# Two program blocks made one, the second layer's scores issued for two heads at a time, and work shifted between four engines

## The chip, the cores and the metric

The kernel runs on all 8 cores of one Trainium2 chip, one batch element per core, with no traffic between the cores. The time is the device time of the slowest core in microseconds. Names of engines: TensorE (PE; its weight loads PEld), VectorE (DVE), ScalarE (ACT), GpSimd (POOL), SyncE (SP), which here issues every DMA.

## The reference

Two layers of gated cross attention, each followed by a feed-forward part, for 100 query rows of width 512 against 722 context rows. Layer 0: softmax attention with 16 heads of 32, then a feed-forward part with weights quantised to -1, 0, 1. Layer 1: attention whose temperature per head comes from a small network fed with three statistics of the head's scores, then a mixture of 8 experts in which each expert picks 24 of the 100 rows by its own column of gate probabilities.

```python
x = x + tanh(g_xattn[0]) * attention0(layernorm(x), ctx)
x = x + tanh(g_ffn[0]) * bit_linear_ffn(layernorm(x))        # inner width 2048
# layer 1: scores -> mean, max, variance of the softmax -> 3-64-64-1 network -> temperature
x = x + tanh(g_xattn[1]) * attention1(layernorm(x), ctx, temperature)
aff = softmax(layernorm(x) @ gate_w.T)                       # 100 x 8
for e in range(8):                                           # top 24 rows of column e
    h = silu(xe @ w_gate[e].T) * (xe @ w_up[e].T)            # inner width 2048
    y[rows_e] += aff[rows_e, e] * (h @ w_down[e].T)
out = x + tanh(g_ffn[1]) * y
```

## The kernel before

The program has two blocks. `trunk_stage` holds both attentions and the first feed-forward part, `mixture_stage` the experts. At the end of a block all engines meet at a barrier (L89).

**The ring.** All large weights come in pieces of 1 MB (128 x 2048 f32) into 24 slots of on-chip memory. The experts have 96 pieces: for each of 32 pairs a gate, an up and a down piece, in the order `ORDER`. Piece n lies in slot `MOE_SLOTS[n % 24]`. Most slots are first used by the trunk, so a piece can be loaded only when what lay there is no longer read: SyncE issues the loads in program order, each behind its wait. In the trunk (L431 to L454) it issues pieces 0 to 18: piece 0 before the query weights of layer 1, pieces 1 and 2 behind them, pieces 3 to 7 after attention 0, 8 to 12 after the feed-forward part, 13 to 18 once all keys and values are computed (`kv_mm`, `NUNITS`). The second block begins with the gate matrix `gwT` (16 KB) and pieces 19 to 23; each later piece waits until TensorE has used the one 24 before it (L1124 to L1126).

**The trunk.** Keys and values of both layers are 28 units of 12 matmuls each, K0, V0, K1, V1; TensorE fills its waits with them (`unit(u, first, end)`). Attention 0 is done in 8 rounds (`Turned.scores`, `exponentials`, `weigh`), one quarter of the heads in two rounds; after the last `weigh` come the first half of unit V1, the division on VectorE, and the projection.

**The scores of layer 1** (L641 to L671). Sixteen heads; each head's 100 x 722 scores are two matmuls of 361 columns with 32 rows of contraction, into two of the eight PSUM banks, so four heads (`SETS`) are in flight. VectorE takes each head's maximum (L1023), ScalarE the exponential with its sum (L823), and the sum of squares is taken on ScalarE for every third head (L817) and else on VectorE (L1013). TensorE waits for the exponential of head h - 4 before it writes head h. Between heads 2 and 3 TensorE does the query projection of the other three quarters. VectorE also prepares the small network's operands (L1029 to L1040). Behind head 15 TensorE does the last value unit (`LAST_VALUES`), the transposes of the maxima, and the small network, with filler matmuls (`keep_busy`, L132) between its steps.

**The mixture.** After the statistics of the rows, TensorE has 18 fillers, transposes the rows (L1160), multiplies with the gate matrix (L1166); then top-24 selection on VectorE, the gathering product (L1181), and the first expert product (L1197).

## Time and profile before

| | us |
|---|---|
| median of the 2 runs | 455.62 (452.39 to 458.85) |
| the profiled execution | 456.42 |
| its span, slowest core (core 0) | 454.5 |
| spans of the eight cores | 441.7 to 454.5 |

| engine | busy us of core 0's span | share |
|---|---|---|
| TensorE, matmuls | 391.8 | 86% |
| TensorE, weight loads | 236.4 | 52% |
| VectorE | 156.8 | 34% |
| ScalarE | 153.9 | 34% |
| GpSimd | 7.6 | 2% |
| DMA queue of SyncE | 124.2 MB | 79.4% of 16 engines |

The profile is one execution. Busy shares are means over stages: the two layers end near 200 us, where the mixture begins. In the second half the DMA engines have no gap; in the first half they rest in several places. A busy TensorE is not one at its peak, since a matmul at the lower granted clock counts as busy for twice as long.

### The profile page before, as it was taken

The numbers are of one execution on the slowest core, as the hardware profiler recorded it, in microseconds if no ns is written. First come the engines' busy times: TensorE is split into PE (matmuls) and PEld (weight loads), VectorE is DVE, ScalarE is ACT, GpSimd is POOL, SyncE is SP. The second block draws the span as 40 slices with busy tenths as digits, with TensorE's granted clock in tenths as the row PEclk, the third lists the DMA queues.
The fourth block names the chain that finished last, engine by engine and source line by source line (L and its number), as shares of the span: only waits on it lengthen the run. The fifth ranks groups of instructions, "written<-read, shape, count | busy, mean of one in ns | idle before, by whom it ended". The sixth has DMA issues, their size and how long they took to land.

```text
span 454.5 us, 7692 instructions; the slowest of 8 cores (441.7 to 454.5 us)
## 1 busy us (share of the span) xinstructions
PE 391.8 (86%) x3270; PEld 236.4 (52%) x3270; DVE 156.8 (34%) x293; ACT 153.9 (34%) x250; POOL 7.6 (2%) x30
## 2 busy tenths in 40 slices
PE   2999989949987997868899999967778969878796
PEld 2986668837555555546554645433233424244263
DVE  2447896647747962233221112101000010000102
ACT  3385676863755764332211222101001001010100
POOL 2000000010010000010000000000000000000000
PEclk9999999997998579999999999967855675675856
DMA  7997561882999029209799999999999999999990
GB/s 192 278 346 260 185 227 58 280 242 97 330 344 392 34 68 397 96 6 394 256 319 352 343 340 348 345 348 324 340 337 331 358 350 342 337 330 340 332 355 18
DMA packets 20475, 124.69 MB, mean 274 GB/s; under 512 B 3110, under 2 KB 4470, under 8 KB 5850
## 3 DMA queue, kind: packets, MB, share of 16 engines
q1 hardware_dynamic: 20442, 124.20, 79.4%
q8 instruction: 26, 0.43, 0.4%
q14 instruction: 7, 0.06, 0.1%
HBM read 123.99 MB, written 0.20 MB: 273 GB/s over the span
## 4 chain that ended last, share of the span: by engine, by line
DMA 29%; PE 24%; DVE 1%; ACT 0%; issue 0%; SPq 0%
DMA ring<-in_moe_gate 22%; PE moe_fb L1220 8%; PE moe_gu L1197 7%; DMA ring<-in_moe_down 7%; PE moe_yb L1197 2%; PE moe_ob L1256 2%; PE moe_ob L135 1%; PE moe_rb L1197 1%; PE moe_rb L1247 1%; PE moe_gu L1247 1%; PE moe_gu L1181 0%; PE moe_fb L1280 0%; DVE KT L1350 0%; PE moe_yb L1166 0%; PE moe_fb L1189 0%
## 5 line engine op out<-in xcount | busy, mean ns | idle before, releaser
L1197 PE MATMUL moe_gu<-ring,V 128*32 128x512 f32 x512 | 82.9, 728 | 13.9 <-DMA ring<-in_moe_gate 12.8
L1220 PEld LDWEIGHTS moe_fb<-both,KT 128*128 128x128 f32 x512 | 73.5, 228 | 34.7 <-issue 32.8
L1372 DVE COPY KT<-moe_gu 128x512 f32<-128x512 f32 x32 | 22.1, 691 | 193.9 <-PE moe_gu L1197 193.9
L1220 PE MATMUL moe_fb<-both,KT 128*128 128x24 f32 x512 | 76.6, 301 | 0.5 <-ACT KT L1305 0.5
L1305 ACT COPY KT<-moe_gu 128x512 f32<-128x512 f32 x32 | 18.6, 586 | 112.4 <-PE moe_gu L1197 112.4
L505 PE MATMUL trunk_big<-w,ctxT 128*128 128x512 f32 (+1 forms) x144 | 41.7, 439 | 0.0
L1197 PEld LDWEIGHTS moe_gu<-ring,V 128*32 128x32 f32 x512 | 12.8, 118 | 46.9 <-issue 40.6
L505 PEld LDWEIGHTS trunk_big<-w,ctxT 128*128 128x128 f32 (+1 forms) x144 | 27.6, 199 | 11.9 <-issue 5.4
L1311 ACT ACTIVATE sg<-moe_fb 128x96 f32<-128x96 f32 x32 | 8.0, 250 | 60.9 <-PE moe_fb L1220 60.9
L1197 PE MATMUL moe_yb<-ring,hT 128*32 128x512 f32 x128 | 21.3, 743 | 7.9 <-DMA ring<-in_moe_down 7.8
L260 ACT ACTIVATE work<-trunk_big 128x1200 f32<-128x1200 f32 x16 | 18.7, 1171 | 22.2 <-PE trunk_big L252 22.2
L529 PE MATMUL trunk_big<-ctxT,w 128*128 128x362 f32 x96 | 17.5, 347 | 8.9 <-ACT ctxT L690 8.9
L529 PEld LDWEIGHTS trunk_big<-ctxT,w 128*128 128x128 f32 x96 | 17.2, 204 | 8.9 <-issue 8.9
L724 ACT ACTIVATE tern<-ring,neg_round 128x2048 fp8e4<-128x2048 f32 x10 | 20.0, 1998 | 4.0 <-DVE ring L879 4.0
L651 PE MATMUL trunk_big<-KT,QM 32*100 32x361 f32 x64 | 18.0, 678 | 3.5 <-ACT work L823 1.9
L1197 PE MATMUL moe_rb<-ring,hT 128*32 128x512 f32 x96 | 17.0, 788 | 4.2 <-DMA ring<-in_moe_down 3.2
L502 PE MATMUL trunk_big<-ctxT,w 128*128 128x362 f32 (+1 forms) x96 | 18.9, 339 | 0.0
L285 DVE RECIPROCAL rden<-trunk_big 128x100 f32<-128x100 f32 x8 | 6.2, 781 | 30.7 <-PE trunk_big L277 30.7
L823 ACT ACTIVATE work<-trunk_big,tops 100x722 f32<-100x722 f32 x16 | 13.6, 856 | 9.0 <-DVE tops L1023 9.0
L277 PE MATMUL trunk_big<-work,ones 128*32 128x100 f32 (+1 forms) x384 | 12.4, 253 | 4.9 <-issue 4.9
L502 PEld LDWEIGHTS trunk_big<-ctxT,w 128*128 128x128 f32 x96 | 15.6, 188 | 2.0 <-DVE w L846 0.5
L1197 PEld LDWEIGHTS moe_yb<-ring,hT 128*32 128x32 f32 x128 | 4.1, 122 | 22.3 <-issue 20.3
(207 smaller groups left out, 432.1 us busy)
## 6 DMA issues: line engine op xcount, KB each, us to landing
ring<-in_moe_gate SPq DMA_DIRECT2D x32, 1024.0 KB, 31.6
ring<-in_moe_up SPq DMA_DIRECT2D x32, 1024.0 KB, 32.2
ring<-in_moe_down SPq DMA_DIRECT2D x31, 1024.0 KB, 32.1
ring<-in_ffn SPq DMA_DIRECT2D x12, 1024.0 KB, 9.3
ring<-in_kv SPq DMA_DIRECT2D x3, 1024.0 KB, 15.2
ring<-in_wq SPq DMA_DIRECT2D x2, 1024.0 KB, 9.8
ring<-in_wo SPq DMA_DIRECT2D x2, 1024.0 KB, 12.4
ring<-in_ctx SPq DMA_DIRECT2D x4, 361.0 KB, 8.1
```

The lines of the kernel that those rows point to most:

```text
L260: self.nc.scalar.activation(self.S.ET[:, n % 2].rearrange("p g t q -> p g (t q)"), self.banks[:, :, 0:CHUNKS * NQ], ACT.Exp).then_inc(self ...
L277: last = nc.tensor.matmul(bank[g * DH:(g + 1) * DH, at:at + NQ], w, S.ET[0:SIZES[j], n % 2, g, t, :], start=(j == 0 and of_head), stop=(j ...
L502: last = nc.tensor.matmul(bank[:, 0:cols.stop - cols.start], w[:, sw, i * D + o * P:i * D + (o + 1) * P], ctxT[:, sc, i, cols], start=star ...
L505: last = nc.tensor.matmul(bank[0:SIZES[g], :], ctxT[:, sc, i, g * P:g * P + SIZES[g]], w[:, sw, i * D:(i + 1) * D], start=start, stop=stop)
L529: last = nc.tensor.matmul(unit_bank(u)[:, 0:cols.stop - cols.start], W[0][:, sw, i * D + o * P:i * D + (o + 1) * P], ctxT[:, sc, i, cols], ...
L651: last = nc.tensor.matmul(head_banks(h)[0:NQ, half, 0:KHALF], S.QM[r:r + DH, c, 0, :], KT1[r:r + DH, c, half * KHALF:(half + 1) * KHALF], ...
L724: nc.scalar.activation(tern[:, n, k, :], piece("f", 4 * n + k), ACT.Sign, bias=S.neg_round[:], saturate=False).then_inc(tern_ready, 1)
L823: nc.scalar.activation(S.junk[0:NQ, n % NE_BUF, :].rearrange("p (s k) -> p s k", s=2), head_banks(n)[0:NQ, :, 0:KHALF], ACT.Exp, bias=S.to ...
L1197: last = nc.tensor.matmul(bank[t * ST:(t + 1) * ST, :], operand(t), w[:, t * BANK:(t + 1) * BANK], start=start, stop=stop)
L1220: last = nc.tensor.matmul(fb[:, p % 2, at:at + CAP], parts[:, 2 * (p % 2) + k, t * P:(t + 1) * P], both[:], start=True, stop=True)
L1305: nc.scalar.copy(parts[:, 2 * (p % 2), :], gu[:, 2 * p % 3, :]).then_inc(gate_out, 1)
L1372: nc.vector.tensor_copy(parts[:, 2 * (p % 2) + 1, :], gu[:, (2 * p + 1) % 3, :]).then_inc(up_out, 1)
```

## The change

- **One block.** `mixture_stage` becomes `mixture`, whose five functions are called at the ends of the trunk's engine programs. Its PSUM tiles are parts of the trunk's `big`. SyncE waits for the second output bias and GpSimd for `y_mm`, before their parts begin. The 18 fillers become 3 at the trunk's end and 6.
- **Loads.** Pieces 0 to 2 are issued after attention 0's last weighing instead of around the query weights. Pieces 19 and 20 are issued after attention 1's last weighing, piece 21 after its projection, all before the gate matrix; 22 and 23 come behind it.
- **Attention 0.** The first half of unit V1 is done ahead of the last weighing, two more matmuls ahead of the last projection.
- **Scores of layer 1.** Heads 0 and 1, and from 4 on each pair of heads, are issued together, first both first halves, then both second halves, with one wait for the later head's banks. Behind heads 0 to 2 come the projection and the whole last value unit, in bank 6, which head 3 needs; head 3 waits for its copy. Two fillers are placed before the transposes.
- **Engines.** ScalarE squares every second head. Six of the network's operand operations go to GpSimd, as do the sum of the key sums; VectorE keeps the query sums.

The diff, cut and without changes of indentation:

```diff
-MOE_SLOTS = [6, 0, 1, *AFTER_FIRST, 4, 3, *AFTER_FFN, *AFTER_VALUES, 5, 2, *AFTER_SECOND, *AT_TOP]
-NSLOT, TRUNK_PIECES = len(MOE_SLOTS), 19
+MOE_SLOTS = [6, 0, 1, *AFTER_FIRST, 4, 3, *AFTER_FFN, *AFTER_VALUES, 5, *AFTER_SECOND, 2, *AT_TOP]
+NSLOT, TRUNK_PIECES = len(MOE_SLOTS), 22
-        mb, tops1 = big[:, 5, :], big[:, 6, :]
-        SQUARES_ACT = [h for h in range(NH) if h % 3 == 2]
+        mb, tops1, ones_bank = big[:, 5, :], big[:, 1, :], big[:, 4, :]
+        SQUARES_ACT = [h for h in range(NH) if h % 2 == 1]
         def unit_bank(u):
-            return big[:, u if u < V0 else 0 if u == LAST_VALUES else 6 + u % 2, :]
+            return big[:, u if u < V0 else 6 if u == LAST_VALUES else 6 + u % 2, :]
+        experts = mixture(nc, S, A, out, Mem(nc, ctx, "moe"), big, T1.y_mm, Q.bias_added)
 # SyncE
-                expert_pieces(0, 1)
                 load("wq", 1)
-                expert_pieces(1, 3)
                 sp.wait_ge(T0.pv_mm, DC * ROUNDS)
+                expert_pieces(0, 3)
                 sp.wait_ge(Q.bias_added, 1)
...
-                expert_pieces(18, TRUNK_PIECES)
+                expert_pieces(18, 19)
+                sp.wait_ge(T1.pv_mm, DC * ROUNDS)
+                expert_pieces(19, 21, own_slots=False)
+                sp.wait_ge(T1.y_mm, 1)
+                expert_pieces(21, TRUNK_PIECES, own_slots=False)
                 for sem_in, count in ((mlp_in, 96), arrived("wo", 1)):
                     sp.wait_ge(sem_in, count)
+                experts.sync(sp)
 # GpSimd
                 Q.add_output_bias(pool, 0)
+                pool.wait_ge(k_act, len(FIRST_KEYS_ACT) + V1 - K1)
+                nc.gpsimd.tensor_tensor(S.ksum1[:], S.ksum[:, :, 0], S.ksum[:, :, 1], ALU.add).then_inc(pool_own, 1)
+                pool.wait_ge(mlp_in, 16 * 6)
+                for j, f in enumerate((1.0 / (NQ * NK), -1.0 / NQ, 1.0 / NQ)):
+                    nc.gpsimd.tensor_scalar(S.w1_scaled[:, j, :], S.w1_all[:, :, j], f, None, ALU.mult).then_inc(mlp_ready, 1)
+                nc.gpsimd.tensor_copy(S.w3_all[:], S.w3_col[:].broadcast_to([DM, P])).then_inc(mlp_ready, 1)
                 Q.add_output_bias(pool, 1)
+                pool.wait_ge(qsum_ready, 1)
+                nc.gpsimd.tensor_tensor(S.qk4[:], S.qsum[:], S.ksum1[:], ALU.mult).then_inc(pool_own, 1)
+                nc.gpsimd.tensor_tensor(S.qk_heads[:], ...).then_inc(mlp_ready, 1)
+                experts.gpsimd(pool)
 # TensorE
-                        if u == LAST_VALUES:
-                            pe.wait_ge(first_exp, NH - SETS + 1)
-                        else:
-                            pe.wait_ge(*unit_left(u - 2))
+                        pe.wait_ge(*unit_left(u - 1 if u == LAST_VALUES else u - 2))
...
+                    if n == DC * ROUNDS - 1:
+                        unit(V1, 0, UNIT_MM // 2)
                     T0.weigh(pe, n)
-                unit(V1, 0, UNIT_MM // 2)
+                unit(V1, UNIT_MM // 2, 8)
                 T0.project(pe, DC - 1)
-                unit(V1, UNIT_MM // 2)
+                unit(V1, 8)
...
-                for h in range(NH):
-                    c, r = h // HPC, DH * (h % HPC)
-                    if h == 3:
-                        pe.wait_ge(*unit_left(V1 + 3))
-                        Q.project(pe, 1, 1, unit_bank(V1 + 3), piece("wq", 1))
-                        pe.wait_ge(*unit_left(V1 + 4))
-                        pe.wait_ge(Q.q_out, 4)
-                    if h >= SETS:
-                        pe.wait_ge(first_exp, h - SETS + 1)
-                    for half in range(2):
-                        last = nc.tensor.matmul(head_banks(h)[0:NQ, half, 0:KHALF], ...)
-                    last.then_inc(score1_mm, 1)
-                unit(LAST_VALUES, 0, 9)
+                def second_scores(*heads):
+                    if heads[-1] >= SETS:
+                        pe.wait_ge(first_exp, heads[-1] - SETS + 1)
+                    for half in range(2):
+                        for h in heads:
+                            last = nc.tensor.matmul(head_banks(h)[0:NQ, half, 0:KHALF], ...)
+                            if half == 1:
+                                last.then_inc(score1_mm, 1)
+                second_scores(0, 1)
+                second_scores(2)
+                pe.wait_ge(*unit_left(V1 + 3))
+                Q.project(pe, 1, 1, unit_bank(V1 + 3), piece("wq", 1))
+                unit(LAST_VALUES)
+                pe.wait_ge(Q.q_out, 4)
+                pe.wait_ge(v_act, 2 * KC)
+                second_scores(3)
+                for h in range(HPC, NH, 2):
+                    second_scores(h, h + 1)
+                pe.wait_ge(first_exp, NH - 1)
+                keep_busy(nc, S, ones_bank, 2)
                 pe.wait_ge(max1_ready, NH + 1)
-                pe.wait_ge(first_exp, NH)
                 T1.transpose_tops(tops1)
-                unit(LAST_VALUES, 9)
-                pe.wait_ge(mlp_ready, 1)
+                pe.wait_ge(first_exp, NH)
+                pe.wait_ge(mlp_ready, 5)
...
                 T1.project(pe, DC - 1)
+                keep_busy(nc, S, big[:, 0, :], 3)
+                experts.tensor(pe)
 # ScalarE, between the exponentials
+                    if n == 2:
+                        values_out(LAST_VALUES)
...
-                table_of(ACT.Sqrt)
+                table_of(ACT.Sqrt, column=1)
+                experts.scalar(act)
 # VectorE, between the reductions: queries_out(1, 1) behind square(0) of head 2; qsum alone is left of the operands
+                experts.vector(dve)
 # mixture_stage becomes mixture, five functions in the same block; its tiles lie in big
-        gu = ps("gu", [P, 3, BANK])
-        fb = ps("fb", [P, 2, BANK])
-        yb, ob, rb = (ps(n, [P, BANK]) for n in ("yb", "ob", "rb"))
+    gu, yb, fb, rb, ob = big[:, 0:3, :], big[:, 3, :], big[:, 4:6, :], big[:, 6, :], big[:, 7, :]
+    def sync(sp):
+        sp.wait_ge(bias_added, 2)
         sp.dma_start(gwT[:].rearrange("p c e -> p (c e)"), A["gate_w"]).then_inc(gw_in, 16)
...
+    def gpsimd(pool):
+        pool.wait_ge(y_mm, 1)
+    def tensor(pe):
-                keep_busy(nc, S, ob, 18)
+        keep_busy(nc, S, ob, 6)
```

## Rows read from the trace of the kernel before

**Rows 1.** Spans: core, us from first to last instruction, mean granted TensorE clock
```profile
core 0: 454.5 us, clock 0.847
core 1: 441.7 us, clock 0.853
```

**Rows 2.** Core 0, line L1197 (expert products): ns min/median/max, first and last start
```profile
L1197 PE MATMUL moe_gu<-ring,V x512: 589/617/1062, 217.8 to 437.7; 128*32 128x512 f32 x171
```

**Rows 3.** Core 1, the same line
```profile
L1197 PE MATMUL moe_gu<-ring,V x512: 589/617/1062, 206.5 to 423.8; 128*32 128x512 f32 x171
```

**Rows 4.** Windows of core 0: length, each engine's busy us, PEclk, DMA share, GB/s
```profile
105.00:110.00 5.00, 5.00 (x16) 3.22 (x16) 2.60 (x7) 1.27 (x3) 0.00 (x0) 0.76 0.01 5
...
150.00:155.00 5.00, 4.87 (x13) 2.71 (x12) 5.00 (x10) 4.28 (x10) 0.00 (x0) 0.50 0.00 2
...
205.00:210.00 5.00, 4.67 (x25) 3.61 (x23) 0.00 (x0) 0.78 (x3) 0.25 (x2) 0.86 1.01 418
...
410.00:420.00 10.00, 8.40 (x39) 3.65 (x32) 0.85 (x2) 0.58 (x1) 0.00 (x0) 0.50 0.99 340
```

**Rows 5.** Timeline, TensorE, end of attention 0: start, us, what, [idle before <-releaser]
```profile
96.38 0.72 PE L277 MATMUL trunk_big<-work,V 128*32 128x100 f32 x24 [1.51 <-ACT work L260]
...
101.67 0.88 PE L277 MATMUL trunk_big<-work,ones 128*32 128x100 f32 x12 [4.22 <-issue]
102.48 2.93 PE L505 MATMUL trunk_big<-w,ctxT 128*128 128x512 f32 x6
```

**Rows 6.** DMA queues from 98 to 100 us: packets, MB, share of 16 engines
```profile
q8 instruction: 1, 0.02, 3.0%
```

**Rows 7.** Timeline, TensorE: value units, query projection, scores, the network's first product
```profile
120.72 3.81 PE L505 MATMUL trunk_big<-w,ctxT 128*128 128x512 f32 x15
...
137.66 2.92 PE L204 MATMUL trunk_big<-xnT,ring 128*128 128x100 f32 x24
141.64 1.50 PE L651 MATMUL trunk_big<-KT,QM 32*100 32x361 f32 x16 [1.05 <-DVE QM L211]
...
166.09 0.27 PE L664 MATMUL trunk_big<-varr,w_scaled 100*64 100x16 f32 x2
```

**Rows 8.** Timeline, VectorE: reduction of head 3, last square, start of the mixture
```profile
143.10 0.91 DVE L1023 TENSOR_REDUCE tops<-trunk_big 100x1 f32<-100x722 f32 x1 [1.61 <-PE trunk_big L651]
...
163.29 0.91 DVE L1013 CUSTOM_DVE_ANT_0 work<-work 100x722 f32<-100x722 f32 x1 [0.24 <-ACT work L823]
...
202.45 0.69 DVE L148 BATCH_NORM_STATS2 norm_small<-x 100x6 f32<-100x512 f32 x1 [1.53 <-PEq L89]
...
204.02 0.60 DVE L159 TENSOR_SCALAR V<-x,norm_small 100x512 f32<-100x512 f32 x1
```

**Rows 9.** Timeline, GpSimd
```profile
134.03 1.27 POOL L186 TENSOR_TENSOR x<-x,bias_o 100x512 f32<-100x512 f32 x1 [35.51 <-DVE bias_o L179]
```

**Rows 10.** Timeline, ScalarE: an exponential, the square behind it, the table load after the last
```profile
156.43 0.85 ACT L823 ACTIVATE work<-trunk_big,tops 100x722 f32<-100x722 f32 x1
...
157.41 0.80 ACT L817 ACTIVATE work<-work 100x722 f32<-100x722 f32 x1
...
163.27 1.28 ACT L687 ACT_TABLE_LOAD   x1
```

**Rows 11.** Timeline, TensorE's weight loads in the scores of layer 1
```profile
155.81 0.28 PEld L651 LDWEIGHTS trunk_big<-KT,QM 32*100 32x100 f32 x1 [0.32 <-issue]
```

**Rows 12.** Timeline, TensorE, attention of layer 1
```profile
187.55 0.64 PE L252 MATMUL trunk_big<-QMs,KT 32*128 32x100 f32 x13 [1.88 <-issue]
```

**Rows 13.** Timeline, TensorE, start of the mixture: fillers, logits
```profile
202.45 5.93 PE L135 MATMUL moe_ob<-ones 128*128 128x512 f32 x18 [2.37 <-PEq L89]
...
209.31 0.87 PE L1166 MATMUL moe_yb<-gwT,V 128*100 128x8 f32 x8 [0.33 <-ACT V L1292]
```

**Rows 14.** DMA issues: KB each, median us from issue to landing
```profile
b_col<-in_b SPq DMA_DIRECT2D x2, 0.2 KB, 7.3
gwT<-in_gate_w SPq DMA_DIRECT2D x1, 16.0 KB, 2.7
```

More of the change, by code:

```diff
@@ L296, in project, with program @@
             last.then_inc(self.y_mm, 1)
-def trunk_stage(nc, S, A):
+def program(nc, S, A, out):
     with ExitStack() as ctx:
@@ L341, in trunk_stage @@
                              "clip_ready", "inv_ready", "mlp_ready", "tops_out"))
+        qsum_ready = sem("qsum_ready")
         SETS = NE_BUF = 4
-        mb, tops1 = big[:, 5, :], big[:, 6, :]
-        SQUARES_ACT = [h for h in range(NH) if h % 3 == 2]
+        mb, tops1, ones_bank = big[:, 5, :], big[:, 1, :], big[:, 4, :]
+        SQUARES_ACT = [h for h in range(NH) if h % 2 == 1]
         def squared(n):
@@ L479, in _ @@
                 Q.add_output_bias(pool, 0)
-                Q.add_output_bias(pool, 1)
+                pool.wait_ge(k_act, len(FIRST_KEYS_ACT) + V1 - K1)
[4 more added lines that the diff above has]
+                nc.gpsimd.tensor_copy(S.w3_all[:], S.w3_col[:].broadcast_to([DM, P])).then_inc(mlp_ready, 1)
+                Q.add_output_bias(pool, 1)
+                pool.wait_ge(pool_own, 9)
+                pool.wait_ge(qsum_ready, 1)
+                nc.gpsimd.tensor_tensor(S.qk4[:], S.qsum[:], S.ksum1[:], ALU.mult).then_inc(pool_own, 1)
+                pool.wait_ge(pool_own, 10)
+                nc.gpsimd.tensor_tensor(S.qk_heads[:], S.qk4[:].unsqueeze(2).broadcast_to([P, DC, HPC]),
+                                        S.group[:].unsqueeze(1).broadcast_to([P, DC, HPC]), ALU.mult).then_inc(mlp_ready, 1)
+                experts.gpsimd(pool)
             @block.tensor
@@ L640, in _ @@
                 pe.wait_ge(*unit_left(V1 - 1))
-                for h in range(NH):
-                    c, r = h // HPC, DH * (h % HPC)
-                    if h == 3:
-                        pe.wait_ge(*unit_left(V1 + 3))
-                        Q.project(pe, 1, 1, unit_bank(V1 + 3), piece("wq", 1))
-                        pe.wait_ge(*unit_left(V1 + 4))
-                        pe.wait_ge(Q.q_out, 4)
-                    if h >= SETS:
-                        pe.wait_ge(first_exp, h - SETS + 1)
-                    for half in range(2):
-                        last = nc.tensor.matmul(head_banks(h)[0:NQ, half, 0:KHALF], S.QM[r:r + DH, c, 0, :], KT1[r:r + DH, c, half * KHALF:(half + 1) * KHALF],
-                                                start=True, stop=True)
-                    last.then_inc(score1_mm, 1)
@@ L655, in _ @@
-                unit(LAST_VALUES, 0, 9)
+                def second_scores(*heads):
+                    if heads[-1] >= SETS:
+                        pe.wait_ge(first_exp, heads[-1] - SETS + 1)
+                    for half in range(2):
+                        for h in heads:
+                            c, r = h // HPC, DH * (h % HPC)
+                            last = nc.tensor.matmul(head_banks(h)[0:NQ, half, 0:KHALF], S.QM[r:r + DH, c, 0, :], KT1[r:r + DH, c, half * KHALF:(half + 1) * KHALF],
+                                                    start=True, stop=True)
+                            if half == 1:
+                                last.then_inc(score1_mm, 1)
@@ L664, in _ @@
                 nc.tensor.matmul(mb[0:DM, 0:NH], S.w1_scaled[0:NQ, 2, :], S.varr[0:NQ, :], start=False, stop=True).then_inc(h1_mm, 1)
-                keep_busy(nc, S, big[:, 1, :], 2)
+                keep_busy(nc, S, ones_bank, 2)
                 pe.wait_ge(h1_act, 1)
                 nc.tensor.matmul(mb[0:P, 0:NH], S.w2T[:], S.hid1[:], start=True, stop=True).then_inc(h2_mm, 1)
-                keep_busy(nc, S, big[:, 1, :], 2)
+                keep_busy(nc, S, ones_bank, 2)
                 pe.wait_ge(h2_act, 1)
                 nc.tensor.matmul(mb[0:P, 0:NH], S.w3_all[:], S.hid2[:], start=True, stop=True).then_inc(t_mm, 1)
-                keep_busy(nc, S, big[:, 1, :], 9)
+                keep_busy(nc, S, ones_bank, 9)
                 pe.wait_ge(tops_out, 1)
-                pe.wait_ge(v_act, 2 * KC)
                 for n in range(DC * ROUNDS + 1):
@@ L1024, in _ @@
                                             axis=AXY, op=ALU.max, negate=True).then_inc(max1_ready, 1)
-                    if h >= 2 and h - 2 not in SQUARES_ACT:
+                    if h == 2:
+                        square(0)
+                        Q.queries_out(dve, 1, 1, unit_bank(V1 + 3))
+                    if h >= 4 and h - 2 not in SQUARES_ACT:
                         square(h - 2)
@@ L1028, in _ @@
                         dve.wait_ge(Q.q_out, 4)
[L1029 to L1040 removed]
+                        nc.vector.tensor_reduce(S.qsum[:], S.QM[:, :, 0, :], axis=AX, op=ALU.add).then_inc(qsum_ready, 1)
                 dve.wait_ge(max1_ready, NH)
@@ L1475, in flamingo @@
         S.expert_place, S.expert_piece_in, S.load_expert_piece = expert_place, expert_piece_in, load_expert_piece
-        trunk_stage(nc, S, A)
-        mixture_stage(nc, S, A, out)
+        program(nc, S, A, out)
 def kernel(**inputs):
```

570 lines of the change are left out of this document (274 added, 296 removed).

## The prediction

> **What bounds the kernel now.** I read the spans of the cores first [rows 1], then where each core's first expert product starts [rows 2, 3]. Core 0, the slowest, ends at 454.5 us and starts its experts at 217.8; core 1 ends at 441.7 and starts them at 206.5. The distances are 236.7 and 235.2 us, though the starts lie 11 us apart. The windows say why [rows 4]: at 410 to 420 us the 16 DMA engines are 99% busy at 340 GB/s while TensorE runs at half clock and has time to wait. 72 of the 96 expert pieces of 1 MB can be fetched only once the products have freed slots. So the second half is a fixed length behind the first product, and each microsecond before that product counts in full. What follows is core 0's way to it, stage by stage.
>
> **A. The first expert pieces move behind attention 0.** In the last weighing of attention 0 TensorE stands 4.22 us in the middle of 48 equal matmuls, and the profile shows nothing that it waits for [rows 5]. One block of instructions, a packet of queue 8, comes in just then [rows 6], while the query weights and, behind them, expert piece 1 are moved. I read it as an instruction block that is late behind bulk transfers. The clock halves after it: the next six matmuls take 2.93 us [rows 5] where six cost 6 x 0.254 = 1.5 at full clock (15 in 3.81) [rows 7], and the mean of 0.76 for 105 to 110 us [rows 4] puts its return 2.4 us after 105. From 102.5 to 107.4 at half clock costs 2.4 us of work, so up to 4.2 + 2.4 = 6.6 us can come back. The change takes expert pieces 0 and 1 out of that moment, not the query weights. At 418 GB/s [rows 4] 1 MB costs 2.5 us, so 4.2 - 2.5 = 1.7 of the stall goes, and with the rest too short to lose the clock the 2.4 behind it: -4.1; bounds -6.6 and 0.
>
> **B. Six value matmuls ahead of the last weighing.** They fill a wait of 1.51 us for the exponentials [rows 5] with 1.5 us of work, but they need the weights' second half to be split, and if that comes late the weighing does too. +0.5, bounds 0 and +1.5 (all six in the way). Pieces 0 to 2 are issued behind it; piece 2 stood behind ScalarE's sign of an older piece anyway, so the ring is as full as before when it matters.
>
> **C. Scores of layer 1.** VectorE sets the pace here: head 3's reduction starts at 143.10 and the last square ends at 163.29 + 0.91 = 164.2 [rows 8]. The edits take three squares of 0.9 off it and seven small operations of the network's operands. GpSimd did nothing for 35.5 us before its one operation at 134.03, the costliest it has, 1.27 us [rows 9]; seven of those from about 98 us on are done at 107, and the last two, once the query sums are there, near 152; they are needed at 166. So they cost nothing. But ScalarE gets eight squares: two heads cost it 0.85 + 0.98 (start to start, its own square next) + 0.80 = 2.63 us [rows 10]. And head 3 starts later, as its banks are now held by the last value unit, behind the query projection: 137.66 + 2.92 = 140.6 [rows 7], + 12 x 0.254 = 143.6, + a copy (shorter than the exponential's 0.85; 0.6 taken) = 144.2, + 1.5 for the scores [rows 7] = 145.7 instead of 143.1. Exponential and square of head 3, and six pairs: 146.6 + 1.8 + 15.8 = 164.2, no earlier than now. The table load of 1.28 us and its first use follow, so the network starts at 165.7 instead of the 166.4 at which its last operand's matmul ends now [rows 7, 10]: -0.7 at best.
> That needs a TensorE that keeps up. This stage ran at half clock [rows 4], with one weight load every 0.28 + 0.32 = 0.60 us [rows 11]; four of them and the flow of the last make some 2.8 us for a pair. A pair waits for both heads whose banks it takes: 2.8 + 3 x 0.82 on VectorE (reduction, square, reduction; 1.64 apart by two) + 0.98 = 6.3 us for four heads. From 147.5, exponential 3 done, three rounds end at 166.4, the last square at 167.2, the network starts at 168.7: +2.3. The dense value unit that brought the clock back near 165 is gone from there too, and the nine fillers of the network would feel it, for up to 1.3 us. I take +2.5, toward the half-clock end, since the rows show the same matmuls at 0.50 in this stage; bounds -0.7 and +3.6.
> The Trainium skill (TensorE: Matmul & The Clock Gate, "Part 3: Packing small matmuls — row/col tiling") says that matmuls in different groups of 32 rows run at the same time, which speaks for heads side by side. By the rows the old order overlaps already: 16 records, four heads, in 1.50 us [rows 7]. By the page the scores would take a fraction and C would end at its best, -0.7.
>
> **D. Attention of layer 1.** Pieces 13 to 18 waited for the last value unit, which ended just before 166; it now ends near 144, and their 18 us of transfer are over before this attention starts near 171. While they flow now, two stalls of the kind in A stand here, the longer 1.88 us [rows 12]. I take -2.0 for both; bounds -3.8 (twice the longer) and 0.
>
> **E. One block.** VectorE waits 1.53 us at the block's barrier before the statistics, and its normalised rows are there at 204.6 [rows 8]; TensorE's 18 fillers hold it until 202.45 + 5.93 = 208.4 [rows 13]. With nine fillers and no barrier both are ready at 203.1: -5.2. But the gate matrix is late next. It is now issued behind pieces 19, 20 and 21, two of which leave at about 197.8. A 0.2 KB load behind big ones lands after 7.3 us, the gate matrix alone after 2.7 [rows 14]. Transfers begin some 1.4 us after their issue, and 3 MB at 2.5 to 3.1 us each end at 206.7 to 208.5. The logits start at about 207.2 instead of 209.31 [rows 13]: -2.1. Bounds -5.2 (it does not queue) and 0 (the waiting TensorE falls to half clock, and 4 + 9 fillers take 1 to 2 us more). The ring is full earlier than before, which is worth nothing: it waits for the first product.
>
> **Sum.** -4.1 + 0.5 + 2.5 - 2.0 - 2.1 = -5.2 us. The profiled execution took 456.42 (span 454.5); the median shown is 0.8 lower: 455.6 - 5.2 = 450.4.
>
> **Rivals.**
> 1. *All of it arrives*: A -6.6, B 0, C -0.7, D -3, E -4.5, together -14.8: 441. For it: the clock could stay full in C, with the value unit just before the scores, and core 1 is 11 us ahead at the first product in the same program. Against: the query weights stay, the gate matrix queues. Under 446.5 (2%) 9 of these 15 us must come. Chance 0.28.
> 2. *The pair loop costs more than the rest gives*: slower. Its place is C. At 8.1 us a round of four heads instead of 6.3, three rounds lose 5.4 us more and the gain is gone; at 11 us the kernel is 2% slower, 465. For it: half clock and one wait for two heads. Against: VectorE and ScalarE need only 5.3 us a round, and nothing else stands in the loop. 457 to 462. Chance 0.12, a third of it beyond 2%.
> 3. *The stalls are not the transfers' doing*: A and D bring nothing, 450.4 + 6.1 = 456.5. For it: core 1 moves the same pieces and is still 11 us ahead at its first product, so the transfers alone do not decide it. Chance 0.10. The Trainium skill (Runtime: NRT & Kernel Launch, "Instruction fetch mechanics") says that instructions come in blocks of 16 KiB over the sequencer's own DMA queue, mostly hidden. By that rule this rival holds; the trace agrees on the block [rows 6], and against the hiding stand the 4.22 us.
> 4. *The end does not follow the first product*, as the rate falls when all cores load at once: no change, 455. Against it: the two distances above. Chance 0.04.
>
> **Numbers.** The likeliest case has 0.46, and by itself 446 to 454. About 2% is what a measurement of this kernel tells from no change. The range, 441 to 458, leaves out the lower 0.10 of rival 1 and 0.08 of rivals 2 and 3 at the top. Faster by over 2%: 0.30 (rival 1 and the low edge of the likeliest). Slower: 0.05. Within 2%: 0.65.
>
> **What would show it.** A: no idle of over 2 us in the last weighing of attention 0. C: a granted clock of 0.50 in the scores, head 3's reduction some 8 us after the first one where it is 5.4 now (143.10 against the 137.7 of the projection's start), ScalarE and not VectorE busy throughout. D: little DMA in the attention and no stall over 1 us. E: the logits start when the gate matrix lands, some 3 us after the copy of the transposed rows. First product to end: 234 to 238 us on each core. I am wrong if the scores stay at full clock, if the gate matrix lands within 3 us, or if new stalls come up in the scores, where pieces 13 to 18 now flow.

## The result, and the profile after

The changed kernel takes 454.68 us (median of 23 runs) where the kernel before takes 452.82 us beside it on the same chip (median of 22). The ratio is 1.0054, with a 95% interval of 1.003 to 1.0079: a little slower, and within 2%. In a second comparison it is 1.0073 (1.0042 to 1.0104). The ratios leave out executions in which part of the chip ran at a lower granted clock, so they are not quotients of the medians. The forecast was 450.4 us, 5.2 below the median of 455.6 shown for the kernel before.

The spans of the changed kernel (columns as in [rows 1]), and where two of its cores start and end the expert products, which are now line 1213 (as in [rows 2, 3]; the first of the rows is core 7, the second core 0):

```profile
core 0: 443.1 us, clock 0.846
...
core 7: 452.9 us, clock 0.863
```
```profile
L1213 PE MATMUL trunk_big<-ring,V x512: 589/617/1063, 217.5 to 436.8; 128*32 128x512 f32 x171
...
L1213 PE MATMUL trunk_big<-ring,V x512: 589/617/1063, 209.4 to 425.4; 128*32 128x512 f32 x171
```

From the first product to the end core 7, one of the two latest, needs 452.9 - 217.5 = 235.4 us and core 0, the earliest, 233.7; in the kernel before the latest and the earliest core needed 236.7 and 235.2. Nothing was lost there. The latest core starts its experts at 217.5, where core 0 started them at 217.8 before [rows 2]: the slowest core arrives no sooner, though the change took a stall of 4.2 us out of its way. The mean over the eight cores shows where that went. Each row below is one profiled execution, the columns are the lengths of the stages in us, and the last but one is the start of the first product. "Residual" is the addition of an attention's result to x, "network" the small network's product with the variances, and all figures are means over the eight cores:

| Kernel | last weighing to residual 0 | scores to network | network to residual 1 | residual 1 to logits | logits to product | first product at | to the end |
|---|---|---|---|---|---|---|---|
| before | 6.6 | 29.5 | 33.8 | 9.3 | 8.4 | 211.6 | 235.6 |
| changed | 4.1 | 32.1 | 32.6 | 9.9 | 10.4 | 214.6 | 235.5 |
| difference | -2.5 | +2.6 | -1.2 | +0.6 | +2.0 | +3.0 | -0.1 |

The rest of the +3.0 lies outside the table: the last weighing itself starts at 96.9 instead of 95.0 us on the mean, and the stretch from residual 0 to the scores is 0.3 shorter.

TensorE of the changed kernel, core 7, at three places (timeline; columns as in [rows 5]):

```profile
96.02 1.67 PE L521 MATMUL trunk_big<-w,ctxT 128*128 128x512 f32 x6
97.62 0.72 PE L277 MATMUL trunk_big<-work,V 128*32 128x100 f32 x24
98.16 1.12 PE L277 MATMUL trunk_big<-work,ones 128*32 128x100 f32 x24
...
138.46 1.47 PE L667 MATMUL trunk_big<-KT,QM 32*100 32x361 f32 x12 [0.76 <-ACT V L744]
141.87 5.34 PE L667 MATMUL trunk_big<-KT,QM 32*100 32x361 f32 x16 [1.94 <-ACT work L852]
148.23 5.34 PE L667 MATMUL trunk_big<-KT,QM 32*100 32x361 f32 x16 [1.02 <-ACT work L852]
154.59 2.73 PE L667 MATMUL trunk_big<-KT,QM 32*100 32x361 f32 x8 [1.02 <-ACT work L852]
...
198.85 0.56 PE L1176 MATMUL trunk_big<-ident,V 100*128 100x100 f32 x4 [0.97 <-DVE V L159]
199.20 0.48 PE L135 MATMUL trunk_big<-ones 128*128 128x512 f32 x1
207.36 1.47 PE L1182 MATMUL trunk_big<-gwT,V 128*100 128x8 f32 x8 [7.69 <-DMA gwT<-in_gate_w]
208.69 2.05 PE L135 MATMUL trunk_big<-ones 128*128 128x512 f32 x4
```

The first three rows answer to [rows 5]: the 48 matmuls run with no gap, behind the six value matmuls of part B. The middle rows answer to [rows 7]: four heads (16 records) every 148.23 - 141.87 = 6.36 us, each time after a wait for ScalarE's exponentials. The last ones answer to [rows 13]: the operands of the logits are there at about 199.7, and TensorE stands 7.69 us for the gate matrix.

VectorE in the scores (as in [rows 8]: the first row begins with head 3), and windows of core 7 (columns as in [rows 4]):

```profile
139.92 1.73 DVE L1052 TENSOR_REDUCE tops<-trunk_big 100x1 f32<-100x722 f32 x2 [4.07 <-PE trunk_big L667]
...
144.63 0.91 DVE L1052 TENSOR_REDUCE tops<-trunk_big 100x1 f32<-100x722 f32 x1 [0.86 <-PE trunk_big L667]
```
```profile
142.00:154.00 12.00, 10.56 (x32) 3.84 (x32) 9.84 (x17) 10.08 (x23) 0.42 (x2) 0.50 0.99 341
...
165.00:171.00 6.00, 6.00 (x17) 3.98 (x21) 3.35 (x10) 1.90 (x4) 0.00 (x0) 0.50 0.02 5
...
195.00:203.00 8.00, 3.70 (x16) 2.20 (x14) 2.49 (x6) 2.10 (x4) 2.79 (x9) 0.97 0.96 295
203.00:212.00 9.00, 4.64 (x16) 3.82 (x17) 1.51 (x8) 1.84 (x4) 0.00 (x0) 0.50 0.88 321
```

In 142 to 154 neither TensorE (10.56 of 12), VectorE (9.84) nor ScalarE (10.08) is full: they wait for each other. In 203 to 212 the clock has fallen to its lower level, 1.2 GHz, after TensorE stood idle, and with it come the 2.0 us lost between logits and first product. The cause of the idling is one row of the DMA issues of core 7 between 190 and 220 us (as in [rows 14]; it was 2.7 us before):

```profile
gwT<-in_gate_w SPq DMA_DIRECT2D x1, 16.0 KB, 11.0
```

On the eight cores this landing takes 7.6 to 11.0 us. The whole queue, from the issue of piece 19 to the landing of the gate matrix, is longer still. SyncE's issues of piece 19 and of the gate matrix, on core 7 and then on core 0, and core 0's landing time:

```profile
193.19 0.33 SPq L1491 DMA_DIRECT2D ring<-in_moe_gate  x1
...
196.27 0.46 SPq L1138 DMA_DIRECT2D gwT<-in_gate_w  x1
...
188.25 0.33 SPq L1491 DMA_DIRECT2D ring<-in_moe_gate  x1
...
191.33 0.37 SPq L1138 DMA_DIRECT2D gwT<-in_gate_w  x1
```
```profile
gwT<-in_gate_w SPq DMA_DIRECT2D x1, 16.0 KB, 8.0
```

That is 196.27 + 11.0 - 193.19 = 14.1 us on core 7 and 11.1 on core 0; over the eight cores 10.7 to 14.1, mean 12.5.

### The profile page after: what moved, and what is told of

The parts are those of the page before. It is cut to its first block, busy times and chain, and to the rows that moved or that the text cites. A ratio compares the mean times of both kernels' runs of the same rounds, so it can differ in the third digit from the quotient of the medians.

```text
span 452.9 us, 7664 instructions; the slowest of 8 cores (443.1 to 452.9 us)
## 1 busy us (share of the span) xinstructions
PE 380.5 (84%) x3263; PEld 230.4 (51%) x3263; DVE 153.5 (34%) x280; ACT 156.9 (35%) x256; POOL 9.6 (2%) x37
## 4 chain that ended last, share of the span: by engine, by line
PE 44%; DMA 41%; DVE 7%; ACT 5%; issue 1%; SPq 1%; DVEq 0%
DMA ring<-in_moe_gate 22%; DMA ring<-in_moe_down 14%; PE trunk_big L1213 8%; PE trunk_big L521 6%; PE trunk_big L1236 5%; PE trunk_big L545 4%; PE trunk_big L135 3%; PE trunk_big L667 2%; DMA gwT<-in_gate_w 2%; PE trunk_big L277 2%; PE trunk_big L518 2%; PE trunk_big L252 2%; PE trunk_big L204 2%; ACT work L260 2%; DMA ring<-in_ctx 1%
## 5 line engine op out<-in xcount | busy, mean ns | idle before, releaser
L1213 PE MATMUL trunk_big<-ring,V 128*32 128x512 f32 x512 | 80.5, 708 | 20.1 <-DMA ring<-in_moe_gate 18.7
L1386 DVE COPY KT<-trunk_big 128x512 f32<-128x512 f32 x32 | 22.1, 692 | 192.6 <-PE trunk_big L1213 192.6
L1236 PEld LDWEIGHTS trunk_big<-both,KT 128*128 128x128 f32 x512 | 71.3, 222 | 31.4 <-issue 29.5
L1236 PE MATMUL trunk_big<-both,KT 128*128 128x24 f32 x512 | 74.4, 296 | 0.5 <-ACT KT L1320 0.5
L1320 ACT COPY KT<-trunk_big 128x512 f32<-128x512 f32 x32 | 18.7, 587 | 111.3 <-PE trunk_big L1213 111.3
L1213 PE MATMUL trunk_big<-ring,hT 128*32 128x512 f32 x224 | 37.0, 739 | 10.3 <-DMA ring<-in_moe_down 8.4
L1213 PEld LDWEIGHTS trunk_big<-ring,V 128*32 128x32 f32 x512 | 12.5, 116 | 50.5 <-issue 48.2
L135 PE MATMUL trunk_big<-ones 128*128 128x512 f32 x40 | 16.9, 569 | 2.0 <-ACT work L852 2.0
L1052 DVE TENSOR_REDUCE tops<-trunk_big 100x1 f32<-100x722 f32 x16 | 14.3, 906 | 9.0 <-PE trunk_big L667 8.9
L910 DVE TENSOR_SCALAR ring<-ring,w_scale 128x2048 f32<-128x2048 f32 x12 | 15.1, 1283 | 0.2
## 6 DMA issues: line engine op xcount, KB each, us to landing
ring<-in_moe_up SPq DMA_DIRECT2D x32, 1024.0 KB, 32.2
ring<-in_moe_down SPq DMA_DIRECT2D x31, 1024.0 KB, 32.5
ring<-in_kv SPq DMA_DIRECT2D x3, 1024.0 KB, 13.2
```

The lines of the kernel that those rows point to most:

```text
L135: nc.tensor.matmul(bank[:, 0:BANK], S.ones[:].bitcast(F32R), S.ones[:].bitcast(F32R).unsqueeze(1).broadcast_to([P, BANK // P, P]), start=T ...
L910: nc.vector.tensor_scalar(r, r, S.w_scale[:, n:n + 1], ROUND, ALU.mult, ALU.add).then_inc(rounded, 1)
L1213: last = nc.tensor.matmul(bank[t * ST:(t + 1) * ST, :], operand(t), w[:, t * BANK:(t + 1) * BANK], start=start, stop=stop)
L1236: last = nc.tensor.matmul(fb[:, p % 2, at:at + CAP], parts[:, 2 * (p % 2) + k, t * P:(t + 1) * P], both[:], start=True, stop=True)
L1320: nc.scalar.copy(parts[:, 2 * (p % 2), :], gu[:, 2 * p % 3, :]).then_inc(gate_out, 1)
L1386: nc.vector.tensor_copy(parts[:, 2 * (p % 2) + 1, :], gu[:, (2 * p + 1) % 3, :]).then_inc(up_out, 1)
```

## The experiments

The theory from the two traces: two parts eat the gain, the gate matrix behind three expert pieces in SP's queue, and the common wait of two heads. The rival: TensorE's half clock and the delay of head 3 by the last value unit, whatever the queue and the wait do. Each ratio is to the kernel before beside it on the same chip, so ratios are compared and not times. "Changed kernel" means the one of the diff above.

**Gate matrix first.**

```
  sp.wait_ge(T1.pv_mm, DC * ROUNDS)
+ sp.wait_ge(Q.bias_added, 2)
+ experts.gate(sp)              # the gate matrix's load, taken out of experts.sync
  expert_pieces(19, 21, own_slots=False)
```

> The changed kernel, with the gate matrix issued right behind the last attention-1 weighing, ahead of pieces 19 and 20, instead of behind pieces 19 to 21. Queue theory: the gate matrix is what the logits wait for in the changed kernel (4.4 to 7.8 us), so it lands about 3 us after its issue, the wait is gone on all cores, residual to logits falls from 9.9 to about 3 to 4 us and, since the end follows the first product by a fixed 233.7 to 237.2 us, the time falls by about 7 us, ratio to before about 0.99, 446 to 449 us. Rival (the half clock of TensorE and the score stage make the loss, and the ring's bandwidth has to be paid anyway): the logits come earlier but the pieces behind come later or the product's end moves, time within 1.5 us of the changed kernel's, ratio 1.00 to 1.006.

Measured: 451.77 us, ratio 0.9904 (0.9872 to 0.9937). Core 3, one of the later ones, timeline of TensorE, and the landing of its gate matrix:

```profile
199.41 0.56 PE L1179 MATMUL trunk_big<-ident,V 100*128 100x100 f32 x4 [0.99 <-DVE V L159]
199.75 0.48 PE L135 MATMUL trunk_big<-ones 128*128 128x512 f32 x1
200.56 0.87 PE L1185 MATMUL trunk_big<-gwT,V 128*100 128x8 f32 x8 [0.32 <-ACT V L1310]
```
```profile
gwT<-in_gate_w SPq DMA_DIRECT2D x1, 16.0 KB, 3.5
```

Residual to logits falls from a mean of 9.9 to 4.1 us on every core, logits to first product from 10.4 to 9.0 on the mean, the first product comes at 207.5 instead of 214.6, and the ratio falls by 0.015 to 0.017, about 7 us. The order of one 16 KB load turns the change from a loss into a gain.

**No early pieces.** The other way to free the gate matrix: `TRUNK_PIECES` 19 instead of 22, and the two `expert_pieces` calls for 19 to 21 dropped.

> The changed kernel with pieces 19, 20, 21 no longer ahead of the gate matrix: 19 pieces in the trunk as before, the gate matrix and then 19 to 23 once the residual's inputs are done. Queue theory: the gate matrix lands about 3 us after its issue at the last weighing's projection, logits come 4 to 7 us sooner than in the changed kernel, ratio to before 0.985 to 0.995; as good as issuing the gate matrix first if the early issue of 19 to 21 is worth nothing. Rival (early pieces are what the change gains at the end): the product's end falls back by the 3 us of the pieces, ratio 1.00 or above.

Measured: 453.4 us, ratio 0.9942 (0.9908 to 0.9977). Residual to logits is 4.1 us here too, and the first product comes at 207.4. That is the queue theory's range; the rival, with 1.00 or above, falls. Against the gate matrix first the difference (0.004) lies inside the intervals. The stretch from first product to end is 241.3 us here and 239.4 there, in one execution each, so what the early pieces are worth stays open.

**One head at a time.**

```
- second_scores(h, h + 1)
+ second_scores(h)
+ second_scores(h + 1)
```

> The changed kernel with the second attention's scores issued one head at a time from head 4 on (one wait for a head instead of one for two heads, row groups not alternated); all else as in the change. Theory (the pair makes TensorE wait for the second head's exponentials, and the wait and the half clock make 6.36 us for four heads): scores to network falls from 32.2 to 29.5 to 31 us, time 1 to 2.5 us less than the changed kernel's, ratio to before 0.998 to 1.003. Rival (head 3's delay by the last value unit and ScalarE's 8 squares set the stage): scores to network stays within 0.5 us of 32.2, ratio 1.003 to 1.008.

Measured: 457.42 us, ratio 1.0016 (0.9978 to 1.0053). The timeline of core 7 now has one unbroken run where the changed kernel had three rounds:

```profile
142.67 11.70 PE L667 MATMUL trunk_big<-KT,QM 32*100 32x361 f32 x32 [0.32 <-ACT work L853]
```

32 records, eight heads, in 11.70 us are 5.85 us for four heads instead of 6.36, and scores to network is 29.4 us, as before the change (29.5), with the last value unit still early and the squares still half on ScalarE. So the pairing alone made the 2.7 us of this stage. The ratio is 0.004 to 0.006 below the changed kernel's, about 2 us, but its interval overlaps both of those, so the time alone does not show it. Head 3's delay is not shown to be free by this, since half of the squares on ScalarE came with it; the stage as before, below, is 1.3 us shorter.

**The pair in the order of its heads.** Wait and order parted:

```
- for half in range(2):
-     for h in heads:
+ for h in heads:
+     for half in range(2):
```

> The changed kernel with the wait for two heads kept but the four matmuls of a pair in the order of the heads (head h both halves, then head h + 1) instead of alternating: parts the wait from the order. If the common wait and late second reduction cost the 2.7 us of scores to network: 31.5 to 32.2 us again. If the alternation does (the first head of a pair is finished only after three of its four matmul groups, so VectorE starts later): 29.5 to 30.5 us. If alternating across row groups gains anything on TensorE, as the packing is meant to, it is slower than 32.2.

Measured: 460.87 us, ratio 1.0112 (1.005 to 1.0173), not told apart from the changed kernel's. Scores to network is 31.6 us on the mean (31.2 to 32.2 by core), so it is the common wait that costs. Core 5, two pairs:

```profile
151.59 2.74 PE L667 MATMUL trunk_big<-KT,QM 32*100 32x361 f32 x8 [0.21 <-ACT work L852]
155.00 2.74 PE L667 MATMUL trunk_big<-KT,QM 32*100 32x361 f32 x8 [0.68 <-ACT work L852]
```

A pair takes 2.74 us in turn and 2.73 us alternating (row at 154.59 above): the order of the row groups gains nothing.

**The first pieces moved, alone.** On the kernel before, pieces 0 to 2 behind attention 0:

```
- expert_pieces(0, 1)
  load("wq", 1)
- expert_pieces(1, 3)
  sp.wait_ge(T0.pv_mm, DC * ROUNDS)
+ expert_pieces(0, 3)
```

> The kernel before with one edit: pieces 0, 1, 2 of the experts' weights issued only behind attention 0's last weighing, wq of layer 1 ahead of them. Theory: the TensorE stall of 0 to 4.6 us inside the last weighing is made by these early transfers; weighing to residual 0 falls to 4.1 us on all 8 cores (before: 3.9 to 10.8, mean 6.6), and the ratio to before is 0.99 to 0.997. Rival (the stall is not theirs, or the slowest core of a usual execution does not have it): stall stays, or ratio 0.998 to 1.002.

Measured: 453.71 us, ratio 0.995 (0.9913 to 0.9987). Weighing to residual is 3.9 to 4.2 us on seven cores. On core 0 a stall is left (timeline):

```profile
95.52 0.51 PE L277 MATMUL trunk_big<-work,ones 128*32 128x100 f32 x12
97.26 0.88 PE L277 MATMUL trunk_big<-work,ones 128*32 128x100 f32 x12 [1.23 <-issue]
98.07 2.70 PE L504 MATMUL trunk_big<-w,ctxT 128*128 128x512 f32 x6
```

It sits at the same instruction as the one of 4.22 us [rows 5], and the query weights were moving. In the two executions of the kernel before, 12 of 16 cores need over 5 us for this stretch; here it is one of 8. So the pieces made most of the stalls, and by itself this edit is worth 0.5% of the time, 2.3 us, and not 4.1. In attention 1, where pieces 13 to 18 still move, the stalls stay: all eight cores have at least one of over 1 us.

What TensorE waits for in a stall can be read from the packets. Over the fourteen traces it stands 54 times for over 0.9 us between 85 and 200 us with no releaser, and 53 of these end 1.1 to 1.6 us after a packet of queue 8, the queue of instructions, has landed. The reading of [rows 6] as a late instruction block fits all but one of them; the profile does not say for which engine a packet was.

**Both kernels again.** For traces on one chip with the next two.

> The kernel before, unchanged, for a trace on the same chip as the three runs beside it, since the stretch from the first product to the end was 235.6 us on the mean of the cores in the first traces and 238.7 to 241.3 us in the runs on a second chip. If that stretch is the chip's, before and changed kernel agree here within 1.5 us; if it answers to when the first product starts (the earlier, the longer), the kernel that comes first to its product has the longer stretch. TensorE stall in the last weighing expected again, 0 to 4.6 us by core, mean near 2.5.

> The changed kernel, unchanged, beside the others on one chip. Expected as in the first result: ratio to before 1.003 to 1.008; weighing to residual 4.1, scores to network 32.1, residual to logits 9.9 and logits to first product 10.4 us on the mean of the cores.

Measured: the kernel before 455.14 us, the changed one 457.2 with the ratio 1.0073 named above. First product to end: 235.7 and 236.9 us, within the 1.5 expected if the stretch is the chip's. Weighing to residual before: 3.9 to 11.0, mean 7.4; changed: 4.0. Scores to network 29.6 and 31.8, residual to logits 8.7 and 10.1, logits to product 8.4 and 10.3: the same picture.

**Gate matrix first and one head at a time.**

> The changed kernel with both edits: the gate matrix issued ahead of pieces 19 and 20, and the second attention's scores one head at a time. Queue and pair theories together: residual to logits 4.1, scores to network 29.4, so the first product comes 2 to 3 us before that of the run with the gate matrix alone and about 9 us before the changed kernel's; ratio to before 0.980 to 0.988. Rival (the transfers become the bound, so that an earlier product is paid back by a longer stretch to the end): product 2 to 3 us earlier, time as with the gate matrix alone, ratio 0.987 to 0.993.

Measured: 447.0 us, ratio 0.9836 (0.9797 to 0.9875). Scores to network 29.4, residual to logits 4.1, first product at 204.7, 9.2 us before the changed kernel beside it. In the stages the gains add up. It beats both kernels. But first product to end is 238.6 us, 1.7 longer than in the changed kernel on the same chip: in these two executions the mean end moves by 7.4 of the 9.2 us. It was timed again below.

**The same, with the score stage as before.** Besides, the last value unit goes back behind head 15 in two parts, and the squares go to ScalarE for every third head; the two fillers before the transposes are left out.

> The changed kernel with the gate matrix first and the whole second score stage as in the kernel before (one head at a time, last value unit after head 15 in two parts, squares on ScalarE for every third head), the network's operands still on GpSimd. If the placing of the last value unit and the split of the squares matter, it differs from the run with single heads alone by over 0.3 %; scores to network 28.5 to 29.5 us, ratio to before 0.978 to 0.988. Rival (only the pairing mattered): equal within 0.3 %.

Measured: 448.86 us, ratio 0.988 (0.9843 to 0.9916), not told apart from the last one. But the stages differ: scores to network 28.1 instead of 29.4, network to residual 34.9 instead of 32.7. Timeline of TensorE in attention 1, core 0 and then core 2, a window of core 2 there, and the instruction queue of core 0 from 171 to 173.5 us (as in [rows 6]):

```profile
174.23 0.71 PE L277 MATMUL trunk_big<-work,V 128*32 128x100 f32 x9 [2.55 <-issue]
...
173.43 0.44 PE L277 MATMUL trunk_big<-work,V 128*32 128x100 f32 x9 [0.76 <-issue]
180.20 1.09 PE L252 MATMUL trunk_big<-QMs,KT 32*128 32x100 f32 x13 [1.87 <-issue]
```
```profile
158.00:176.00 18.00, 15.12 (x333) 12.25 (x336) 4.67 (x14) 7.75 (x11) 0.00 (x0) 0.91 0.91 282
```
```profile
q8 instruction: 1, 0.02, 3.7%
```

With the late unit, pieces 13 to 18 are moved in this attention again (282 GB/s), and the stalls of [rows 12] are back. The changed kernel has none of over 0.9 us there on any core. The late unit also brings the clock back for the network: on core 2 it is 1.00 from 158 to 162 us, where the early unit leaves 0.50 from 155 to 160. From the network to the first matmul of the attention it is 5.0 us here and 7.6 with the early unit; from there to the residual, 29.9 against 25.0.

**Gate matrix first and one head at a time, again; a later product; fewer squares on ScalarE.**

> The kernel of gate_single again (gate matrix first, one head at a time), as the partner of the two runs beside it: ratio to before 0.980 to 0.988, first product near 205 us, first product to end 238 to 239 us on the mean of the cores.

> gate_single with 30 more filler matmuls on TensorE ahead of the transposes of the mixture stage (36 instead of 6), which makes the logits and the first product 5 to 7 us later and changes nothing else. Theory (the rest of the expert pieces flows at a fixed rate from the first refill on, and the first refill needs the first product, but in gate_single the transfers of the first 24 pieces are not over when the first product runs): the time rises by the delay less 2 to 3 us, that is by 2.5 to 4.5 us; first product to end falls from 238.6 to about 236. Rival 1 (the end follows the product one to one): time up by 5 to 7 us. Rival 2 (the end is set by transfers alone): time unchanged within 1 us.

```
- keep_busy(nc, S, ob, 6)       # later product: ahead of the transposes of the mixture
+ keep_busy(nc, S, ob, 36)
```

Measured: 449.95 us, ratio 0.9887 (0.9844 to 0.9929) for the kernel without and 453.83 us, ratio 0.9978 (0.9948 to 1.0009) for the one with 30 fillers more. The repeat gives 0.9887 where the same kernel had 0.9836, and its interval overlaps that of the gate matrix first alone (0.9904): single heads on top of it are shown in the stages, not by the time. Core 5 without and then with the 30 fillers:

```profile
190.84 2.66 PE L135 MATMUL trunk_big<-ones 128*128 128x512 f32 x9
...
204.04 1.92 PE L1217 MATMUL trunk_big<-ring,V 128*32 128x512 f32 x16 [0.70 <-issue]
```
```profile
190.59 9.43 PE L135 MATMUL trunk_big<-ones 128*128 128x512 f32 x39
...
209.39 1.92 PE L1217 MATMUL trunk_big<-ring,V 128*32 128x512 f32 x16 [0.70 <-issue]
```

The mean first product moves from 204.7 to 209.2, 4.5 us, and the ratio by 0.0091, 4.1 us of 454.8. First product to end is 240.3 and 240.2 us. The delay is less than the 5 to 7 us expected. My theory, that 2 to 3 us of it are given back by a shorter last stretch, falls by these two traces; the first rival, one to one, holds. The ratios alone leave 1.8 to 6.5 us and would not decide it.

> gate_single with the squares on ScalarE only for every third head (5 of 16 instead of 8), the others on VectorE; last value unit still early. ScalarE is busy for 97 % of the stage in gate_single and VectorE for 95 %. Theory (ScalarE sets the pace at 2.63 us per pair with one square): each head of the stage that loses its square on ScalarE saves 1.0 us there, but VectorE then takes 1.81 us per head with a square and about 0.9 more elsewhere, so scores to network falls by 0.5 to 1.5 us and the time by as much, ratio 0.2 to 0.3 % lower. Rival (VectorE becomes the pace): no gain or 0.5 us of loss.

Fewer squares on ScalarE: `SQUARES_ACT` with `h % 3 == 2`, and VectorE taking its squares from head 3 on. Measured: 450.44 us, ratio 0.9899 (0.9867 to 0.9931). Scores to network is 30.3 us, 0.9 longer. The windows of core 7, with half of the squares on ScalarE (first experiment with both edits) and then with a third:

```profile
142.00:154.00 12.00, 12.00 (x35) 7.76 (x34) 11.45 (x20) 11.74 (x29) 0.42 (x2) 0.50 1.00 338
```
```profile
145.00:155.00 10.00, 9.87 (x27) 5.35 (x25) 10.00 (x18) 8.15 (x19) 0.00 (x0) 0.50 0.99 329
```

VectorE goes from 11.45 of 12 to 10.00 of 10 and becomes the pace: the rival. In this stage half of the squares is the better split beside single heads; the times (0.9899 and 0.9887) are not told apart.

## Why the prediction was wrong

The model it stood on held for this pair of kernels: the second half has much the same length behind the first product (233.7 to 237.2 us on the eight cores, 234 to 238 forecast), and a later product moved the end one to one. The direction was wrong because of step E; what A and the base were counted against made the miss larger.

**E is the step that failed.** It was forecast at -2.1, with 0 as its worst end, and measured +2.6: +0.6 from residual to logits, +2.0 from there to the first product. Two of its terms were mis-sized.

The first is the queue. From the issue of piece 19, at about 197.8, to logits at 207.2 the forecast allows 9.4 us, 10.7 at most, for three pieces of 1 MB and the gate matrix; measured are 10.7 to 14.1 us, mean 12.5. That core 7 starts its logits at 207.36 is a coincidence: its queue began at 193.19. Counted from the residual, the logits were forecast after 207.2 - 200.2 = 7.0 us and come after 9.9, where the kernel before takes 9.3. With the 1.4 us that the forecast allows for a start, three pieces take 9.7 us on core 0 and 12.7 on core 7, 3.2 and 4.2 us each, against the 2.5 to 3.1 read from windows elsewhere. One core of each pair of neighbours is the slow one: of cores 0 and 1, 2 and 3, 4 and 5, 6 and 7 the one whose queue starts later needs 13.2 to 15.0 us and the other 10.7 to 12.5, in all 16 pairs of the four traces that have this queue (changed kernel twice, single heads, pair in turn). Each core's clock starts at its own first instruction, and why the later one is slower was not tested.

The second is the clock. The forecast left it to the bound, as 1 to 2 us. TensorE stood idle for 4.4 to 7.8 us where about 3 were expected, and the fillers and the routing behind it ran at 0.50: +2.0 us on the mean. With the gate matrix first residual to logits takes 4.1 us, 5.2 less than before, which is the best end I had given for E. The order of one load lay between that and the result.

**A**: right in its mechanism, the term mis-sized. No gap over 0.31 us is left in the last weighing on any core, though the forecast had left 2.5 us of it to the query weights, and moving the pieces alone takes most of the stalls away. Not all: in the ten other traces with the pieces moved one core each of two kernels has a stall of over 1 us there. But -4.1 was read off core 0 of one execution, which had one of the longest stalls; by itself the edit is worth 2.3 us of the time, and the mean of the stretch fell by 2.5. The Trainium skill (Runtime: NRT & Kernel Launch, "Instruction fetch mechanics") says that this fetch is mostly hidden; the traces do not agree with hidden where expert pieces are being moved: the stretch of 3.9 us takes over 5 on 12 of 16 cores, and 53 of 54 stalls end just behind an instruction packet.

**The base** was mis-sized as well: I started from a profiled execution of 456.42 and a median of 455.6 of two runs, and 22 runs have a median of 452.82. A forecast of -5.2 from there is 447.6; the miss is 7 us and not 4. That 454.68 lies within the range of 441 to 458 says nothing for the mechanism, since the direction was missed.

**B**: forecast +0.5. The six matmuls take 1.67 us where a wait of 1.51 stood [rows 5]. The last weighing starts later by 1.0 us on the mean over all executions of either sort (95.6 and 96.6), with single executions at 95.0 to 95.9 and 96.0 to 97.2; 0.2 of it is work against wait, and what makes the rest was not tested alone.

**C**: forecast +2.5, measured +2.6. The pair loop was priced at 6.3 us for four heads (its terms add up to 6.24) and takes 6.36; the clock is 0.50. Head 3's reduction is late as forecast (139.92 against 132.10 for the first). What that costs by itself was not tried: single heads with the same delay, and with half of the squares on ScalarE, reach the old 29.4 us, and the stage without either takes 28.1. One part of the working was beside the point: ScalarE is not busy throughout (10.08 of 12), as nothing is. The Trainium skill (TensorE: Matmul & The Clock Gate, "Part 3: Packing small matmuls — row/col tiling") has row groups run at the same time. That rule does not need the new order: 2.73 against 2.74 us for a pair.

**D**: forecast -2.0, measured -1.2 in the first pair of traces and -0.7 in the second (33.2 to 32.5). This net figure hides two larger ones. The stalls are gone, and come back with the pieces, as shown: from the first matmul of the attention to the residual the mean falls from 29.1 to 25.0 us (28.5 to 25.0 in the second pair), more than the -2.0 forecast and about its bound of -3.8. Against it, the network before the attention is slow: 7.5 instead of 4.75 us from its product with the variances to that first matmul, on the mean of the cores. The nine fillers, in the kernel before on core 0 and in the changed one on core 7:

```profile
168.24 2.35 PE L135 MATMUL trunk_big<-ones 128*128 128x512 f32 x9
...
166.50 4.21 PE L135 MATMUL trunk_big<-ones 128*128 128x512 f32 x9
```

The second runs in the window at 0.50 shown above (165 to 171). The forecast had up to 1.3 us for this, counted under C; it is 2.8, and the late value unit gives 2.6 of it back.

By the measured stages: A -2.5 us, later start +1.9, residual 0 to scores -0.3 (29.0 to 28.7), C +2.6, D -1.2, E +2.6 make +3.1 us, for +3.0 at the first product. Of the rivals, 3 is refuted by the moved pieces and by the returning stalls, and 4 by the delay. Rival 2 had the sign, but by luck: its place was the pair loop at 8.1 us or more, and the loop stayed at 6.36; no rival had the gate matrix as the thing that turns the sign.

Left open: what sets the fixed stretch itself. Its mean over the cores is 235.5 to 241.3 us in the executions here, and a later product alone does not change it. On one chip, in one execution each, it is 235.7 and 236.9 us for the two kernels and 238.6 and 238.5 for the two with the gate matrix first, so it seems not to be the chip's alone. Nor was it tried what B costs alone.

## What to carry to other kernels

When a load is moved into an earlier queue position, read what else is in that queue: a small load that something waits for goes ahead of the megabytes that nobody waits for yet. A wait for several buffers at once is as late as the last of them, and pays only if the joined work gets shorter; look for one record of each order before pairing. Price a queue by landings on all cores, not by the bandwidth of another window. And size a stall over all cores and executions, not from the slowest core of one.

## What was not expected of the hardware

The 16 KB load landed 1.5 to 4.0 us after its issue when none of the three loads of 1 MB stood ahead of it, and 7.6 to 11.6 us when they stood ahead of it in the same queue. The core of each pair whose queue started later was the slower one, 16 times of 16. Nearly every stall of TensorE without a releaser, 53 of 54, ended 1.1 to 1.6 us after an instruction packet had landed, and 52 of the 54 stand in the four traces in which pieces 13 to 18 move during attention 1. And TensorE's clock stayed at 0.50 in the scores while it was busy for 12.00 of 12 us with matmuls of 32 rows (the window of the single-head kernel above).
